# Second attention's columns ordered by halves, and the keys' pair exchange by a copy and two on-chip transfers

### Which function is being tuned?

```python
x = x + tanh(g_xattn[0]) * L0_xattn(ctx, layernorm(x), Wq, Wk, Wv)      # 8 heads, softmax
x = x + tanh(g_ffn[0]) * L0_ffn(layernorm(x), ...)                      # 128 -> 512 -> 128, relu
x = x + tanh(g_xattn[1]) * L1_xattn(layernorm(x), ctx, ctx, Wq, Wk, Wv)
x = x + tanh(g_ffn[1]) * L1_ffn(layernorm(x), ...)                      # quantized, gelu

def _L1_xattn_ref(q, k, v, Wq, Wk, Wv):
    qh = _xpos(q @ Wq, inverse_scale=False)
    kh = _xpos(k @ Wk, inverse_scale=True)
    scores = einsum('bld,bmd->blm', qh, kh) * decay_mask
    return scores @ (v @ Wv)

def _xpos(x):      # rotate_half: (x0, x1, x2, x3, ...) -> (-x1, x0, -x3, x2, ...)
    return x * dup(cos * scale) + rotate_half(x) * dup(sin * scale)
```

### Which lines change?

The key and query columns of the second attention are stored with all even channels first and all odd channels after them (`by_halves`), in the weights and in the tables. The pair partner of a channel is then 64 partitions away. The keys are made by one product instead of two. ScalarE copies it from PSUM to `kraw[..., 0, :]` (`k_kc`), and two transfers issued by SyncE write the upper half of the partitions to the lower half of `kraw[..., 1, :]` and the reverse. The multiplication by the tables reads `kraw` in SBUF instead of the PSUM bank, and the bank is released by the copy. The queries keep their two products. The lists of pieces of TensorE, VectorE, ScalarE and GpSimd are written in a new order; SyncE's transfers and stores get a list too.

```diff
-HALF = F // 2
+HALF_D = D // 2
...
 PE_ORDER = (
...
-    "b_t.7 d_ht0.3 d_ht1.3 b_up.7 c_t.6 d_down.3 d_t4.4 c_qq.6 d_up0.4 d_up1.4 b_down.7 c_s.6 d_t4.5 c_o.6 d_up0.5 w_end.0 "
-    "w_end.1 w_end.2 c_t.7 w_end.3 d_up1.5 c_qq.7 d_ht0.4 w_end.4 c_s.7 d_ht1.4 w_end.5 c_o.7 d_t4.6 d_down.4 w_end.6 "
-    "d_ht0.5 w_end.7 d_up0.6 d_ht1.5 d_up1.6 d_down.5 d_t4.7 w_end.8 d_up0.7 d_up1.7 w_end.9 w_end.10 w_end.11 w_end.12 "
-    "d_ht0.6 w_end.13 d_ht1.6 w_end.14 d_down.6 d_ht0.7 d_ht1.7 d_down.7 w_end.15 ")
...
+    "d_ht0.2 d_ht1.2 a_pt1.7 a_pv0.7 d_down.2 d_t4.3 k_kk.7 c_t.5 b_t.6 d_up0.3 d_up1.3 a_pv1.7 c_qq.5 w_end.0 b_up.6 "
+    "w_end.1 c_s.5 w_end.2 c_o.5 b_down.6 d_ht0.3 b_t.7 d_ht1.3 w_end.3 d_down.3 d_t4.4 b_up.7 c_t.6 d_t4.5 d_up0.4 d_up1.4 "
+    "c_qq.6 b_down.7 c_s.6 d_up0.5 d_up1.5 c_o.6 w_end.4 w_end.5 c_t.7 c_qq.7 d_ht0.4 d_ht1.4 w_end.6 c_s.7 w_end.7 "
+    "d_down.4 c_o.7 d_t4.6 d_ht0.5 d_up0.6 d_up1.6 d_ht1.5 d_down.5 w_end.8 w_end.9 w_end.10 d_t4.7 w_end.11 d_up0.7 "
+    "w_end.12 d_up1.7 w_end.13 d_ht0.6 w_end.14 w_end.15 d_ht1.6 d_down.6 d_ht0.7 d_ht1.7 d_down.7 ")
...
+SP_ORDER = "swap.0 swap.1 swap.2 swap.3 swap.4 swap.5 store.0 swap.6 store.1 store.2 swap.7 store.3 store.4 store.5 store.6 store.7"
...
-        watt = sb("watt", [P, 8, D])
+        watt = sb("watt", [P, 7, D])
...
+        kraw = ring("kraw", 2, [P, 2, GT])
...
-            sp.dma_start(watt[:, 6:8, :], watt_in[:, 6:8, :]).then_inc(ld_wkk, 16)
+            sp.dma_start(watt[:, 6:7, :], watt_in[:, 6:7, :]).then_inc(ld_wkk, 16)
...
-            for g in range(G):
+
+            def swap(g):
+
+                sp.wait_ge(kc_ready, g + 1)
+                for k in range(2):
+                    here, there = slice(k * HALF_D, (k + 1) * HALF_D), slice((1 - k) * HALF_D, (2 - k) * HALF_D)
+                    sp.dma_start(kraw[g % 2][here, 1, :], kraw[g % 2][there, 0, :]).then_inc(swapped[g % 2], 16)
+
+            def store(g):
                 sp.wait_ge(res_ready, T * g + T)
                 sp.dma_start(out[g], res[g % 2][:, :, :]).then_inc(stored[g % 2], 16)
+
+            run(SP_ORDER, locals())
             for k in range(2):
                 sp.wait_ge(stored[k], 8 * G)
...
             def w_end(_):
 
-                pe.wait_ge(kk_ready, G)
+                pe.wait_ge(kc_ready, G)
                 fill(bK[:, 0, :])
 
             def k_kq(g):
                 pe.wait_ge(ld_wk, 16)
                 pe.wait_ge(ld_ctx[part(g)], 16)
                 if kbefore(g) is not None:
-                    pe.wait_ge(kk_ready, kbefore(g) + 1)
+                    pe.wait_ge(kc_ready, kbefore(g) + 1)
                 mm(kbank(g)[:, 0:GT], watt[:, W_K0, :], ctx[:, g, :])
                 pe.wait_ge(ld_xT[part(g)], 16)
                 pe.wait_ge(wqc_ready, 1)
...
                 pe.wait_ge(ld_wkk, 16)
                 pe.wait_ge(v1_ready, g + 1)
                 pe.wait_ge(vbd_ready, g + 1)
-                for j in range(2):
-                    m = mm(kbank(g)[:, j * GT:(j + 1) * GT], watt[:, W_KK + j, :], ctx[:, g, :])
-                m.then_inc(kk_done, 1)
+                mm(kbank(g)[:, 0:GT], watt[:, W_KK, :], ctx[:, g, :]).then_inc(kk_done, 1)
 
...
             def d_t4(g):
                 pe.wait_ge(t4_ready, g + 1)
                 if g == 0:
-                    pe.wait_ge(kk_ready, EARLY[-1] + 1)
+                    pe.wait_ge(kc_ready, EARLY[-1] + 1)
...
             def k_kk(g):
                 dve.wait_ge(ld_const1, 16)
-                dve.wait_ge(kk_done, g + 1)
+                dve.wait_ge(swapped[g % 2], 32 * (g // 2 + 1))
                 behind(dve, k1_ready, g, 2)
-                rotate(kk[g % 2], kbank(g), C_TAB["kc"][0], kk_ready)
+                rotate(kk[g % 2], kraw[g % 2][:, :, :].rearrange("p j c -> p (j c)"), C_TAB["kc"][0], kk_ready)
...
+            def k_kc(g):
+                act.wait_ge(kk_done, g + 1)
+                behind(act, kk_ready, g, 2)
+                copy(kraw[g % 2][:, 0, :], kbank(g)[:, 0:GT], kc_ready)
...
+def by_halves():
+
+    import numpy as np
+    return np.arange(D).reshape(D // 2, 2).T.reshape(-1)
...
+    for name in ("qc", "qs", "kc", "ks"):
+        put[name] = put[name][by_halves()]
...
-    rot = np.arange(D) ^ 1
+    halves = by_halves()
+    rot = halves ^ 1
...
-    watt = np.stack([i["L0_xattn_Wk"].T, i["L0_xattn_Wv"].T, i["L1_xattn_Wv"], i["L0_xattn_Wq"].T, wq1, wq1[:, rot], wk1, wk1[:, rot]], 1)
+    watt = np.stack([i["L0_xattn_Wk"].T, i["L0_xattn_Wv"].T, i["L1_xattn_Wv"], i["L0_xattn_Wq"].T, wq1[:, halves], wq1[:, rot], wk1[:, halves]], 1)
```

More of the change, by code:

```diff
@@ L206, in build_program @@
         t5_ready = sems("t5_ready0 t5_ready1")
-        stored = sems("stored0 stored1")
+        stored, swapped = sems("stored0 stored1"), sems("swapped0 swapped1")
         ld_x, ld_xT, ld_ctx = [[sem(f"{n}{j}") for j in range(3)] for n in ("ld_x", "ld_xT", "ld_ctx")]
@@ L211, in build_program @@
         st_done, mv_ready, root_ready = [[sem(f"{what}{n}") for n in range(5)] for what in ("st", "mv", "root")]
-        kq_done, vv_done, kk_done, kbd_ready, qT_ready, vbd_ready, v1_ready, kk_ready, k1_ready = sems(
-            "kq_done vv_done kk_done kbd_ready qT_ready vbd_ready v1_ready kk_ready k1_ready")
+        kq_done, vv_done, kk_done, kc_ready, kbd_ready, qT_ready, vbd_ready, v1_ready, kk_ready, k1_ready = sems(
+            "kq_done vv_done kk_done kc_ready kbd_ready qT_ready vbd_ready v1_ready kk_ready k1_ready")
         s_half, s_done, mx_ready, shifted, prob_ready, pT_done, probT_ready, pv_done, rsum_ready, att_ready, x1_ready = sems(
```

### What did one profiled run look like?

One profiled execution on the slowest core, in us unless ns is written; L12 is line 12 of the kernel. 1 busy time (PEld: TensorE's weight loads), 2 busy tenths in 40 slices (PEclk: granted clock), 3 DMA queues, 4 the chain that ended last, 5 costly groups with the idle time before them and its releaser, 6 DMA issues.

```text
span 147.5 us, 4003 instructions
## 1 busy us (share of the span) xinstructions
PE 135.4 (92%) x1284; PEld 114.4 (78%) x1284; DVE 120.0 (81%) x414; ACT 106.1 (72%) x254; POOL 88.0 (60%) x160
## 2 busy tenths in 40 slices
PE   4899999999999999999999999999998988676873
PEld 4579877888879979868987798799896877465652
DVE  0209384399999679999988999999899999999972
ACT  0447777699248855988989999999995862826961
POOL 3100098266649465818557887496788586876450
PEclk9999999999999999999999999999999999999998
DMA  4999800000000000000001000000000010001102
GB/s 117 240 383 415 343 0 0 7 0 2 4 0 2 0 4 0 4 2 0 0 7 36 0 0 27 15 4 0 2 34 7 2 36 0 2 4 36 36 2 71
DMA packets 4628, 6.81 MB, mean 46 GB/s; under 512 B 768, under 2 KB 3200, under 8 KB 4608
## 3 DMA queue, kind: packets, MB, share of 16 engines
q1 hardware_dynamic: 3456, 5.57, 10.5%
q10 hardware_dynamic: 1152, 0.99, 2.3%
HBM read 5.51 MB, written 1.05 MB: 44 GB/s over the span
## 4 chain that ended last, share of the span: by engine, by line
PE 60%; POOL 17%; issue 13%; DVE 4%; ACTq 2%; ACT 1%; POOLq 1%; DVEq 0%
PE bankB L276 16%; PE bankS L276 14%; PE bankK L276 10%; PE bankC L276 7%; PE bankD L276 6%; PE bankS L376 4%; POOL t_rstd L948 3%; POOL t_t L1007 3%; POOL t_t L1001 2%; POOL t_tr L970 2%; POOL t_x3b L1013 2%; POOL t_tr L965 1%; POOL t_q L990 1%; PE bankB L283 1%; PE bankC L283 1%
## 5 line engine op out<-in xcount | busy, mean ns | idle before, releaser
L948 POOL TENSOR_TENSOR t_rstd<-t_mv,t_mhalf 128x2 f32<-128x2 f32 x32 | 22.3, 703 | 15.1 <-DVE t_mv L517 14.5
L510 DVE BATCH_NORM_STATS2 t_stats<-t_x 128x6 f32<-128x128 f32 x64 | 14.7, 276 | 6.9 <-DMA t_x<-in_x 6.1
L979 POOL TENSOR_TENSOR t_x<-t_att,t_x 128x256 f32<-128x256 f32 x8 | 5.8, 730 | 20.0 <-DVE t_att L602 20.0
L276 PE MATMUL bankB<-t_w,t_hT 128*128 128x128 f32 x128 | 17.1, 277 | 0.0
L276 PEld LDWEIGHTS bankB<-t_w,t_hT 128*128 128x128 f32 x128 | 15.8, 192 | 0.7 <-issue 0.3
L862 ACT ACTIVATE t_hT<-bankB,t_b 128x256 f32<-128x256 f32 x32 | 13.1, 473 | 4.1 <-PE bankB L276 4.0
L276 PE MATMUL bankB<-t_xnT,t_w 128*128 128x256 f32 x64 | 15.7, 388 | 0.0
L276 PEld LDWEIGHTS bankS<-t_vbd,t_probT 128*64 128x64 f32 x256 | 11.9, 137 | 2.3 <-issue 1.2
L583 DVE TENSOR_REDUCE t_mx<-bankS 128x8 f32<-128x512 f32 x16 | 10.2, 680 | 4.0 <-PE bankS L276 4.0
L276 PE MATMUL bankS<-t_vbd,t_probT 128*64 128x34 f32 x256 | 13.3, 227 | 0.0
L276 PEld LDWEIGHTS bankB<-t_xnT,t_w 128*128 128x128 f32 x64 | 11.7, 190 | 2.0 <-issue 0.5
(11 more groups left out here) (130 smaller groups left out, 366.9 us busy)
## 6 DMA issues: line engine op xcount, KB each, us to landing
out<-t_res SPq DMA_DIRECT2D x8, 128.0 KB, 1.7
t_ctx<-in_ctxT SPq DMA_DIRECT2D x1, 640.0 KB, 8.1
t_xT<-in_xT SPq DMA_DIRECT2D x1, 640.0 KB, 9.0
t_x<-in_x SPq DMA_DIRECT2D x1, 640.0 KB, 10.0
t_w<-in_w SPq DMA_DIRECT2D x2, 256.0 KB, 7.0
t_rows<-in_rows ACTq DMA_DIRECT2D x1, 448.0 KB, 7.2
t_watt<-in_watt SPq DMA_DIRECT2D x2, 128.0 KB, 4.9
t_ctx<-in_ctxT SPq DMA_DIRECT2D x1, 256.0 KB, 5.3
```

The source lines that it names most:

```text
L276: return nc.tensor.matmul(out_, lhsT, rhs, start=start, stop=stop)
L510: m = V.bn_stats(stats[:, n, g % 2, t, 0:6], src[:, t, :])
L948: Q.tensor_tensor(rstd[n][g][:, :].unsqueeze(2), mv[n][g][:, :, 1:2], mhalf[:, 0:T].unsqueeze(2), ALU.pow).then_inc(root_ready[n], 1)
```

### How long did it take before?

| | before |
|---|---|
| time, median of 3 runs | 151.12 us |
| time of the profiled execution | 149.34 us |
| its span in the trace | 147.5 us |
| TensorE (PE) busy | 135.4 us, 92% |
| VectorE (DVE) busy | 120.0 us, 81% |
| ScalarE (ACT) busy | 106.1 us, 72% |
| GpSimd (POOL) busy | 88.0 us, 60% |
| granted TensorE clock | 0.996 of full speed |

### What was predicted before the run?

TensorE was taken as full from 20 to 120 us, VectorE from 120 to 130 us. Of 6.1 us freed on TensorE, 3.5 us were to count: 151.12 - 3.5 = 147.6 us, range 145.0 to 150.8 us.

### What happened to the run time?

Run time stayed within half a per cent, up by 0.42%.

| | before | after |
|---|---|---|
| median of 20 runs | 148.98 us | 149.55 us |
| ratio after / before | | 1.0042, 95% interval 1.0025 to 1.0059 |
| span of the profiled execution | 147.5 us | 147.9 us |
| TensorE (PE) busy, records | 135.4 us, 1284 | 133.6 us, 1268 |
| VectorE (DVE) busy | 120.0 us | 118.0 us |

The kernel became 0.4% slower.

A forecast was written before the change was run, and what follows sets the result against it.

The forecast's parts named there:

- The size of what leaves TensorE: TensorE, almost all from 20 to 120 us: eight removed key products, two records of 379 ns each, free 6.1 us.
- A little over half of it, 3.5 us, was to reach the end: Whole run: 3.5 of TensorE's freed 6.1 us shorten it before VectorE and ScalarE set the pace; last 27 us stay.
- The exchange itself was put at nothing: ScalarE gets eight copies, 3.1 us; two transfers, about 1.7 us each, should be hidden; the sum adds nothing for them.
- only reads SBUF: VectorE's key multiplication: its work stays, 0.686 us per group, with only its source changed to SBUF.
- the keys are needed much later: The second attention's keys: late need should hide the two transfers of about 1.7 us each.
- The way to the other side: 60 to 100 us: ScalarE and VectorE set the pace, TensorE's freed time becomes waiting, four copies add 1.5 us: 152.6 us.

### Why was the prediction wrong?

It forecast 147.6 us from 151.12 us, 2.3% faster; the kernel took 149.55 against 148.98 us, 0.4% slower. The direction was wrong. The time lay inside the range of 145.0 to 150.8 us by luck: the range was counted from 151.12 us, 2.1 us above the 148.98 us that the kernel before measured, and so it held that kernel's own time as well.

**The size of what leaves TensorE.** The prediction took two records of 379 ns for each removed product, 6.1 us for eight. The row that it read is that of the values' products, which stay; the keys' records have the same median. A record's length is not what it costs: four records of this shape in a row last 1.03 us, one every 0.217 us, and the summed busy time of the key products fell from 13.8 to 10.3 us. So 3.5 us left TensorE. Of such readings the Trainium skill, "Perfetto Trace Analysis", section "Identifying the Most-Contended Engine", says that matmul busy share does not tell how close TensorE is to its limit, since its instructions are pipelined; this trace agrees that they are pipelined: records of 0.379 us follow each other every 0.217 us.

**A little over half of it, 3.5 us, was to reach the end.** With the second product left out alone, and every list as before, the kernel took 0.991 of the time before (0.9878 to 0.9942), 1.3 us less: a little over a third of the 3.5 us that left TensorE. (Its 147.54 us equal the forecast by chance; that was counted from 151.12 us.) Both engines count, neither in full: with VectorE's multiplications of the queries cut by 2.1 us in the changed kernel, and GpSimd's additions behind them by 0.9, the trace was 0.5 us shorter, counted from VectorE's first maximum of the first attention's scores. (VectorE takes this maximum once for each group; below it serves as a milestone.) That VectorE sets the pace late fits its 9.97 of 10 us from 120 to 130 us in the kernel after.

**The exchange itself was put at nothing.** This is the step that failed. The prediction said that VectorE's multiplication of the keys "only reads SBUF" and that the transfers are hidden because "the keys are needed much later". In the changed kernel the transfers are hidden: no wait of VectorE for one is listed. But VectorE takes the keys up in a fixed list between other work, so the multiplication had to stand later in it, and that later place is not free. With the exchange put into the old lists and the multiplications a few pieces behind it, VectorE waited 2.4 us for transfers and the kernel took 1.0284 of the time before; the same without the transfers took 1.0007. With the multiplications 3.7 to 13.5 us behind the copies no transfer was waited for, and the kernel took 1.0019: the wait was gone and so was the gain of 1.3 us.

**The main cause.** In the old lists the gain of 1.3 us is given back by the later places of VectorE's key multiplications, which the exchange asks for (two of GpSimd's additions moved with them), and not by the copies and transfers themselves. With one product per group, the multiplications late and all copies and transfers taken out, the kernel took 1.0045 of the time before (1.0008 to 1.0082), against 0.991 (0.9878 to 0.9942) with the multiplications where they were: 1.35%, or 2.0 us. The clearest place is group 6. Its multiplication moved from ahead of VectorE's seventh maximum of the scores to behind it, and from there to the eighth maximum the trace takes 13.80 instead of 12.77 us; 0.62 us of that is the multiplication itself. VectorE is full there (19.58 of 20 us from 80 to 100 us with the product alone left out), while it has room early (15.33 of 20 from 20 to 40 us). Why a later place costs more than the earlier one gives back is only in part explained by this, since a step in which VectorE had room (8.43 of 10.49 us) grew as well, by 0.87 us.

The changed kernel has lists of its own. There the runs show that the order as a whole, and not the copies and transfers, takes the gain: without these it needs 135.1 us, counted from the end of VectorE's first maximum because the start varies from one execution to the next, against 133.9 with the product alone left out of the old lists. That it is the later multiplications in these lists too is argued, not shown. They lie 2.9 to 28.2 us later than before, that of group 6 at 109.50 instead of 81.31 us; a lead of 2.2 us at 81 us is gone at 96 us. With copies and transfers the changed kernel takes 135.0 us, counted in the same way, against 135.3 before the change.

**The way to the other side.** The prediction saw the danger in ScalarE's copies, 1.5 us in its full stretch. This was not it: with copies and transfers taken out of the changed kernel, the time behind the first maximum was 135.1 us, against 135.0 with them. By the medians that run was 0.6% faster (148.87 against 149.55 us); in the traces this lies ahead of the first copy.

**What stays open.** What the eight later multiplications cost one by one; how much of the changed kernel's own loss lies in other moves of its lists (with the second product put back, the changed kernel is 2.6 us slower in the trace than the kernel before); where its 0.4% lie, since in the two traces it is 0.65 us later at the first maximum and 0.3 us faster behind it; and whether a list exists that has the exchange and keeps the 1.3 us.

### What carries over to other kernels?

Price work taken off TensorE by the spacing of its records in a run of them, not by their length. Before a latency is called hidden, look at the engine that must pick the result up: in a fixed order a later pick-up moves its work to another place of that engine's list, and here this cost more than the removed products gave. Read that engine's busy time in both places, and measure the later pick-up by itself, since the busy time did not explain all of the loss. And test the saving alone first: here one product left out, with nothing in its place, gave 0.9%, before any cost of the replacement.

### What did the runs show of the hardware that was not expected?

The start varies from one execution to another. Twelve records of useless products ahead of the first scores took 2.77 us in the changed kernel's trace and 1.50 us in that without copies, though the two kernels do the same up to there (timeline of TensorE, one line of each):

```profile
7.25 2.77 PE L288 MATMUL bankB<-t_ones 128*128 128x128 f32 x12
```

```profile
6.77 1.50 PE L285 MATMUL bankB<-t_ones 128*128 128x128 f32 x12
```

They took 1.50 us in the changed kernel with VectorE's query multiplications cut, too, which has all copies and transfers. The first maximum followed at 11.56 and 9.69 us; these 1.87 us are three times the 0.57 us between the medians before and after the change. In both traces eight such records took 2.07 and 2.08 us from 2.03 us on, and short waits of TensorE, up to 0.48 us, lay between. That the records ran at TensorE's lower level, 1.2 of 2.4 GHz, for longer in the one trace would fit the factor of about two, but the granted clock reads 1.00, the upper level, for the first 20 us in both, so no row shows it. The Trainium skill, "TensorE: Matmul & The Clock Gate", section "What's actually happening", gives 1.2 GHz for an array that has been idle. A trace of one execution is therefore best compared from the first common milestone on.
